# Product blocks of two chunks made by one VectorE instruction, with a ring of four double slots

**Trace summary.** The page is one execution under the profiler, slowest core; times in us unless marked ns, Lnnn a source line. Parts: engine busy times, 40 slices in busy tenths (PEclk is TensorE's granted clock), DMA queues, the critical chain, the costliest instruction groups (busy, mean ns, idle before and its releaser), DMA issues.

```text
span 1221.3 us, 14708 instructions
## 1 busy us (share of the span) xinstructions
PE 1117.0 (91%) x5376; PEld 411.6 (34%) x5376; DVE 1121.7 (92%) x580; ACT 715.5 (59%) x1249; POOL 954.0 (78%) x626
## 2 busy tenths in 40 slices
PE   0168999999999999999999999999999999999997
PEld 0013334333333333333333333333333333333343
DVE  0069999999999999999999999999999999998991
ACT  0026565765766576665756676576657666575761
POOL 7776887888888888888898888888888888837320
PEclk9989999999999999999999999999999999999998
DMA  3464625364553525464362536455362546436000
GB/s 91 128 219 133 204 68 188 100 202 142 158 187 85 181 97 187 143 192 153 121 201 70 184 117 201 142 156 189 82 195 89 184 143 193 152 117 219 1 1 0
DMA packets 67014, 171.49 MB, mean 140 GB/s; under 512 B 14368, under 2 KB 23344, under 8 KB 66944
## 3 DMA queue, kind: packets, MB, share of 16 engines
q1 hardware_dynamic: 49232, 161.87, 37.4%
q0 software_dynamic: 16384, 4.23, 5.8%
q10 hardware_dynamic: 1328, 4.47, 1.0%
HBM read 162.11 MB, written 8.40 MB: 140 GB/s over the span
## 4 chain that ended last, share of the span: by engine, by line
PE 53%; DVE 25%; ACT 9%; issue 8%; DMA 3%; POOL 2%; SPq 0%; DVEq 0%; ACTq 0%
PE acc L443 38%; DVE z L669 23%; PE acc L401 8%; ACT xk L543 5%; PE stage L464 3%; POOL looked_up L303 2%; ACT zs L559 1%; PE acc L416 1%; DMA sq<-x_scratch 1%; DMA x_b<-x_scratch 1%; ACT h L578 1%; DVE zvec L696 1%; PE stage L377 1%; PE stage L471 1%; ACT xk L537 0%
## 5 line engine op out<-in xcount | busy, mean ns | idle before, releaser
L669 DVE TENSOR_TENSOR z<-x_b,xk 128x2048 f32<-128x2048 f32 (+1 forms) x477 | 1039.3, 2244 | 10.6 <-ACT xk L537 10.4
L443 PE MATMUL acc<-z,w_cin 128*64 128x512 f32 x3764 | 899.1, 595 | 14.9 <-DVE z L669 10.4
L303 POOL DMA_INDIRECT looked_up<-tbl,idx x512 | 489.6, 956 | 148.8 <-issue 144.1
L443 PEld LDWEIGHTS acc<-z,w_cin 128*64 128x64 f32 x3764 | 291.6, 137 | 590.3 <-issue 557.6
L543 ACT ACTIVATE xk<-acc 32x512 f32<-32x512 f32 x512 | 288.8, 564 | 76.4 <-DVE z L669 69.9
L319 POOL TENSOR_TENSOR zp<-x_b,rep 128x2048 f32<-128x2048 f32 x60 | 272.9, 4573 | 15.4 <-PE acc L401 5.2
L537 ACT ACTIVATE xk<-acc 64x512 f32<-64x512 f32 x256 | 145.9, 570 | 209.1 <-PE acc L416 81.5
L332 POOL TENSOR_TENSOR zp<-x_b,xk_pool 128x2048 f32<-128x2048 f32 (+1 forms) x48 | 191.1, 3982 | 70.7 <-ACT xk_pool L551 28.6
L559 ACT ACTIVATE zs<-acc 128x512 f32<-128x512 f32 x96 | 104.8, 1128 | 89.6 <-DVE zvec L696 65.3
L443 PE MATMUL acc<-zp,w_cin 128*64 128x512 f32 x332 | 150.3, 592 | 0.0
L551 ACT ACTIVATE xk_pool<-acc 32x512 f32<-32x512 f32 x192 | 113.2, 590 | 2.9
(11 more groups left out here) (24 smaller groups left out, 201.6 us busy)
## 6 DMA issues: line engine op xcount, KB each, us to landing
x_b<-x_scratch SPq DMA_DIRECT2D x248, 512.0 KB, 7.5
rep<-x_scratch SPq DMA_DIRECT2D x32, 512.0 KB, 8.4
looked_up<-tbl,idx POOLq DMA_INDIRECT x512, 2.4
x_scratch<-x_t SPq DMA_DIRECT2D x31, 256.0 KB, 2.4
x_b<-x_scratch ACTq DMA_DIRECT2D x8, 512.0 KB, 14.7
sq<-x_scratch SPq DMA_DIRECT2D x16, 256.0 KB
w_cin<-w SPq DMA_DIRECT2D x2, 512.0 KB, 4.6
wt_s<-wt SPq DMA_DIRECT2D x1, 512.0 KB, 6.2
```

The lines of the kernel that those rows point to most:

```text
L303: pool.indirect_dma_start(out=looked_up[:, g % 2, m * D:(m + 1) * D], out_offset=None, in_=tables[m], in_offset=bass.IndirectOffsetOnAxis( ...
L443: last = nc.tensor.matmul(to[H * c:H * (c + 1)], w_cin[:, layer - 1, k], rows_of((s, j, c), u), start=(k == 0), stop=(k == KT - 1))
L669: nc.vector.tensor_tensor(block_at((s, j, c))[:, 0:last], x0_b[:, at, 0:last, c], xk[:, 2 * arr + c].unsqueeze(1).to_broadcast([P, last, N ...
```

**Old kernel.**

| what | us |
|---|---|
| median of three runs (lowest, highest) | 1221.29 (1219.85, 1223.13) |
| profiled execution: its time, its span | 1223.06, 1221.3 |
| TensorE matmul busy | 1117.0 (91%) |
| VectorE busy | 1121.7 (92%) |
| GpSimd busy | 954.0 (78%) |
| ScalarE busy | 715.5 (59%) |
| VectorE busy in the stretch 400 to 600 us | 199.92 |
| TensorE waiting for the tower's first relu (L578), 16 times | 19.1 |
| VectorE waiting for the first group's first `xk` tiles, at 73.87 us | 4.76 |
| GpSimd's last lookup starts | 1067.4 |

**Reference program.**

```python
x0 = xk = e                                   # (2048, 32, 16), rows of 32 tables
for W in (W0, W1, W2):                        # (32, hk, 64)
    xk = relu(einsum('bmd,bhd,mhk->bkd', x0, xk, W))
    outs.append(sum(xk, axis=2))
h = concatenate([outs..., dense_ctx], axis=1) # (2048, 208)
y = relu(relu(h @ W_top1 + b1) @ W_top2 + b2) @ W_top3
```

**Modification.** VectorE makes the blocks of both chunks of a pair in one instruction (128x4096) where it makes both, so it waits for both `xk` tiles of an arrangement, and a tile's slot counts as free when the pair is done. The ring of seven blocks becomes four slots of two blocks each. In half steps the last pair is two instructions. For group 0 the squares are taken by ScalarE from the transposed rows in PSUM and contracted at the start of the first layer; the load by chunk of group 0 is left out, and for the others it goes into `x0_t` and no longer waits for the squares of the group before. The relu of the tower's first layer (`h1_out`) stands ahead of `square` and the next step's tiles on ScalarE. Sizes are written per group (all are 128), and the scratch for GpSimd's DMA descriptors is halved.

```diff
-ZR = 7
+ZR = 4
-        sq = sb("sq", [P, N])
-        x0_b = sb("x0_b", [P, HALVES, T, 2, N])
+        x0_b = sb("x0_b", [P, HALVES, T, 2 * N])
-        z = sb("z", [P, ZR, T, N])
+        z = sb("z", [P, ZR, T, 2 * N])
+        w_sq_first = sb("w_sq_first", [P, CHUNKS, H])
+        sq_first = zs[:].rearrange("p b q -> p (b q)")
...
             def layer0(g, p):
...
+                if g == 0:
+                    pe.wait_ge(sq_ready, 1)
+                    for c in range(2):
+                        nc.tensor.matmul(
+                            to[H * c:H * (c + 1)], w_sq_first[:, 2 * p + c], sq_first[:, 0:cols(0)], start=True, stop=False)
...
             layer0(0, 0)
-            squares(0)
...
             def square(g):
-                act.wait_ge(x0_by_chunk, DMA * (g + 1))
-                nc.scalar.activation(sq[:], sq[:], ACT.Square).then_inc(sq_ready, 1)
+                n = cols(g)
+                if g == 0:
+                    nc.scalar.activation(sq_first[:, 0:n], stage[:, 0:n], ACT.Square).then_inc(sq_ready, 1)
+                else:
+                    act.wait_ge(x0_by_chunk, DMA * g)
+                    nc.scalar.activation(x0_t[:, 0:n], x0_t[:, 0:n], ACT.Square).then_inc(sq_ready, 1)
             def slot_free(s, arr, c):
                 if s > 0:
-                    last = (s - 1, 2 + arr, c)
-                    act.wait_ge(z_ready, z_counts[last if last in dve_made else (s - 1, arr, c)])
+                    pool_makes_it = (arr, c) == (1, 1) and s - 1 in POOL_STEPS
+                    act.wait_ge(z_ready, z_counts[s - 1, arr if pool_makes_it else 2 + arr])
             def xk_tiles(s):
...
-                    if p == 0:
-                        act.wait_ge(squares_done, g + 1)
+                    if g > 0 and p == 0:
+                        act.wait_ge(squares_done, g)
                     else:
-                        act.wait_ge(blocks_used, used[g, 1, "l0"])
+                        act.wait_ge(blocks_used, used[g, p, "l0"])
...
                 xk_tiles(4 * g + 2)
                 take(g, 1, 0)
+                if g > 0:
+                    h1_out(g - 1)
                 if g + 1 < G:
                     square(g + 1)
                 xk_tiles(4 * g + 3)
                 take(g, 1, 1)
-                if g > 0:
-                    h1_out(g - 1)
...
-            def products(s, j, c):
+            def products(s, j):
...
-                    dve.wait_ge(xk_ready, 4 * s + 2 * arr + c + 1)
-                room((s, j, c))
-                last = T // 2 if (s, j, c) in pool_made else T
-                nc.vector.tensor_tensor(
-                    block_at((s, j, c))[:, 0:last], x0_b[:, at, 0:last, c],
-                    xk[:, 2 * arr + c].unsqueeze(1).to_broadcast([P, last, N]), ALU.mult,
-                ).then_inc(z_ready, 1)
+                    dve.wait_ge(xk_ready, 4 * s + 2 * arr + 2)
+                room((s, j))
+                if j == 3 and s in HALF_STEPS:
+                    parts = [(slice(0, T // 2), 2), (slice(T // 2, T), 1)]
+                else:
+                    parts = [(slice(0, T), 1 if j == 3 and s in POOL_STEPS else 2)]
+                for ts, chunks in parts:
+                    nc.vector.tensor_tensor(
+                        pair_at((s, j))[:, ts, 0:chunks * n].rearrange("p t (c n) -> p t c n", n=n),
+                        x0_b[:, at, ts, 0:chunks * n].rearrange("p t (c n) -> p t c n", n=n),
+                        xk[:, 2 * arr:2 * arr + chunks, 0:n].unsqueeze(1).to_broadcast([P, ts.stop - ts.start, chunks, n]),
+                        ALU.mult,
+                    ).then_inc(z_ready, 1)
...
-    nc = bacc.Bacc("TRN2", target_bir_lowering=False, num_devices=1, dynamic_dma_scratch_size=8192)
+    nc = bacc.Bacc("TRN2", target_bir_lowering=False, num_devices=1, dynamic_dma_scratch_size=4096)
```

More of the change, by code:

```diff
@@ L13 @@
 B, M, D, H = 2048, 32, 16, 64
-G = B // P
+SIZES = [P] * (B // P)
+G = len(SIZES)
+FIRST = [sum(SIZES[:g]) for g in range(G)]
 N = 512
@@ L135, in build @@
                 if s == 0 and j % 2 == 0:
-                    for c in range(2):
-                        dve_made[0, j // 2, "l0", c] = len(dve_made) + 1
-                    for part in range(T if j == 0 else 2):
+                    dve_made[0, j // 2, "l0"] = len(dve_made) + 1
+                    for t in range(T):
                         z_count += 1
[L140 to L145, removed]
+                        z_counts[0, j // 2, "l0", t] = z_count
+                dve_made[s, j] = len(dve_made) + 1
+                z_count += 2 if j == 3 and s in HALF_STEPS else 1
+                z_counts[s, j] = z_count
         for g in range(G):
@@ L163, in build, with group_of, pair_at @@
                 used[g + 1, 1, "l0"] = len(used) + 1
-        dve_used = [used[b[:-1]] for b in dve_made]
+        dve_used = [used[b] for b in dve_made]
         pool_used = [used[b[:-1]] for b in pool_made]
         COPY_STEPS = sorted(POOL_STEPS + HALF_STEPS)
-        def block_at(b):
+        def group_of(b):
+            return b[0] if b[2] == "l0" else b[0] // 4
+        def pair_at(b):
             return z[:, (dve_made[b] - 1) % ZR]
         def pool_block_at(b):
-            return zp[:, (pool_made[b] - 1) % PR]
+            return zp[:, (pool_made[b] - 1) % PR, :, 0:cols(group_of(b))]
         def rows_of(b, t):
-            if b not in pool_made or b in dve_made and t < T // 2:
-                return block_at(b)[:, t]
-            return pool_block_at(b)[:, t]
+            if b in pool_made and not (b[0] in HALF_STEPS and b[2] != "l0" and t < T // 2):
+                return pool_block_at(b)[:, t]
+            return of_chunk(pair_at(b[:-1])[:, t], group_of(b), b[-1])
         def half_of(g, p, i):
@@ L189, in pool_copy, with cols, of_chunk, of_x0 @@
             return COPY_STEPS.index(s) + 1
+        def cols(g):
+            return DC * SIZES[g]
+        def of_chunk(rows, g, c):
+            return rows[..., c * cols(g):(c + 1) * cols(g)]
+        def of_x0(g, first, dims):
+            start = x0_dram[g % 2, first:first + 1]
+            return bass.AP(start.tensor, start.offset, dims)
         def x0_copy(g, copy):
-            return x0_dram[g % 2, M * copy:M * (copy + 1)].rearrange("m pr c n -> (m pr c) n")
+            n = cols(g)
+            return of_x0(g, copy * M * CHUNKS * n, [[n, P], [1, n]]), x0_t[:, 0:n]
         def rep_copy(g, p):
-            first = x0_dram[g % 2, 19, p:p + 1]
-            src = bass.AP(first.tensor, first.offset, [[ROW, M], [4 * ROW, 4], [1, 2 * N]])
-            return rep[:, p].rearrange("p c n -> p (c n)"), src
+            n, row = cols(g), CHUNKS * cols(g)
+            return rep[:, p, 0:2 * n], of_x0(g, 19 * row + 2 * p * n, [[row, M], [4 * row, 4], [1, 2 * n]])
         def chunk_copy(g):
-            first = x0_dram[g % 2, 0]
-            return sq[:], bass.AP(first.tensor, first.offset, [[N, CHUNKS], [ROW, M], [1, N]])
+            n, row = cols(g), CHUNKS * cols(g)
+            return x0_t[:, 0:n], of_x0(g, 0, [[n, CHUNKS], [row, M], [1, n]])
         def row_copy(g, p, i, t):
+            n, row = cols(g), CHUNKS * cols(g)
             at, loads = half_of(g, p, i)
-            first = x0_dram[g % 2, T * i + t, p:p + 1]
-            src = bass.AP(first.tensor, first.offset, [[ROW, M], [0, 4], [1, 2 * N]])
-            return x0_b[:, at, t].rearrange("p c n -> p (c n)"), src
+            src = of_x0(g, (T * i + t) * row + 2 * p * n, [[row, M], [0, 4], [1, 2 * n]])
+            return x0_b[:, at, t, 0:2 * n], src
         block = ctx.enter_context(nc.Block())
@@ L258, in front @@
                 if g >= 2:
-                    sp.wait_ge(x0_by_chunk, DMA * (g - 1))
+                    if g >= 3:
+                        sp.wait_ge(x0_by_chunk, DMA * (g - 2))
                     for p in range(PAIRS):
@@ L331, in last_block @@
                 room((s, 3, 1))
+                n = cols(s // 4)
                 nc.gpsimd.tensor_tensor(
-                    pool_block_at((s, 3, 1))[:, first:T], x0_b[:, at, first:T, 1],
-                    xk_pool[:, pool_copy(s) % 2].unsqueeze(1).to_broadcast([P, T - first, N]), ALU.mult,
+                    pool_block_at((s, 3, 1))[:, first:T], of_chunk(x0_b[:, at, first:T], s // 4, 1),
+                    xk_pool[:, pool_copy(s) % 2, 0:n].unsqueeze(1).to_broadcast([P, T - first, n]), ALU.mult,
                 ).then_inc(zp_ready, 1)
@@ L374, in transposes @@
                     pe.wait_ge(y_ready, g - 2)
-                by_coord = looked_up[:, g % 2].rearrange("p (mc q) -> p q mc", q=DC)
+                r = SIZES[g]
+                by_coord = looked_up[0:r, g % 2].rearrange("p (mc q) -> p q mc", q=DC)
                 for q in range(DC):
-                    last = nc.tensor.transpose(stage[:, q * P:(q + 1) * P], by_coord[:, q], ident[:])
+                    last = nc.tensor.transpose(stage[:, q * r:(q + 1) * r], by_coord[:, q], ident[0:r, 0:r])
                 last.then_inc(x0_transposed, 1)
```

(85 more changed lines are left out.)

88 lines of the change are left out of this document (41 added, 47 removed).

**After the run.** Run time went up by 0.98%.

The changed kernel takes 1232.7 us (median of four runs, 1231.4 to 1235.5) against 1222.2 us of the kernel before beside it: a ratio of 1.0098, interval 1.0079 to 1.0118. It is 10.5 us slower, where 1216 us was forecast. The profiled execution has a span of 1230.1 us against 1221.3.

A forecast was written before the change was run, and what follows sets the result against it. The prediction took VectorE, GpSimd and TensorE as full at once, with GpSimd's load holding a steady state that hardly moves. From 1221.3 us it took 2.5, 1.5 and 1 us off: 1216 us, range 1207 to 1225.

The forecast's parts named there:

- GpSimd's load: GpSimd in the steady groups: little slack, lookups and blocks nearly fill its time, so it holds the period.
- sum of 1,100 us: GpSimd's lookups (about 512 x 1.24 us) plus blocks (272.9 + 191.1 us), against a last lookup at 1,067 us.
- the fixed part of one block: VectorE, steady groups: each merge saves at most about 0.065 us; thirteen merges per group give about 0.85 us.
- refill gaps: VectorE idles about 0.4 us for refilled tiles at two step changes per group without a sum between: 0.8 us.
- The sum of the forecast: Whole kernel: 1221.3 - 2.5 - 1.5 - 1 = 1216 us.
- the start: First layer to first tiles: squares out of the way and one 256 KB load fewer gain 2 to 3 us.
- the wait that was to shrink: VectorE's 4.76 us wait between first layer and first tiles, where the squares would no longer stand in between.
- the end: Last two groups, without lookups: two relu waits of TensorE lost, a gain of 1 to 2 us.
- The rival named in the prediction: Refill bubbles at all four step changes, plus the ring: 0.5 us net per group, 1229 us; slower had chance 0.16.

**Why the prediction was wrong.**

**The main cause.** The change also halved the scratch for GpSimd's DMA descriptors, from 8192 to 4096, to make room for the larger ring. With 4096, GpSimd stands still once per group, before the 29th lookup: 3.1 us from lookup to lookup in place of 1.25 in most groups (4.1 at most), 16 times. GpSimd already filled a group's 69.55 us with lookups and blocks. In the trace before, between the following two rows, its longest idle time is 0.31 us:

```profile
609.39 2.38 POOL L332 TENSOR_TENSOR zp<-x_b,xk_pool 128x1024 f32<-128x1024 f32 x1 [0.29 <-DMA x_b<-x_scratch]
678.94 2.37 POOL L332 TENSOR_TENSOR zp<-x_b,xk_pool 128x1024 f32<-128x1024 f32 x1 [0.29 <-DMA x_b<-x_scratch]
```

So its round became about 71.4 us, and the whole kernel followed. With that one number changed in the kernel before, it took 1243.6 us instead of 1221.3 (ratio 1.0191, interval 1.0168 to 1.0214). With a scratch of 7936 in the changed kernel (and a few small tiles laid elsewhere to make room), it took 1208.2 us instead of 1232.7, which is faster than before (ratio 0.9901, interval 0.9874 to 0.9928). So halving the scratch cost 22 to 25 us in either kernel, and the rest of the change gained 11 to 13 us with either scratch.

**The step that failed.** The prediction read GpSimd's load right, as nearly full and as what would hold the period. (Its sum of 1,100 us is rough: it also holds the blocks that GpSimd makes after the last lookup at 1,067 us.) But it took that load as unchanged by the change. The halved scratch stood in the diff and was put at nothing, without a reason, although GpSimd issues all 512 lookups. The missing term was about 1.9 us at the start (the first transposes began at 46.0 us instead of 44.1), and some 1.5 us in each of twelve groups (71.35 us from add to add instead of 69.90).

**The steady state without that** came out as forecast. The prediction let each merge save the fixed part of one block, 0.065 us, and lose about as much again in waits for refilled tiles, so that the steady groups would hardly move. A pair took 4.33 us against 2 x 2.20, so 0.07 us saved. The refill gaps are 0.34 us, twice per group (0.4 forecast). With the large scratch the period was 69.72 us, 0.2 us less than before. The sum of the forecast takes 1 us more off, for which the prediction names no term.

**Start and end were undersized.** The prediction gave the start 2 to 3 us, for the squares that no longer stand ahead of the first tiles and for one 256 KB load less. It gained 4.6 us even with its first stop (VectorE's first sum at 106.67 us instead of 111.25), but not in the wait that was to shrink. VectorE's wait for the first `xk` tiles, before and after:

```profile
73.87 8.88 DVE L669 TENSOR_TENSOR z<-x_b,xk 128x2048 f32<-128x2048 f32 x4 [4.76 <-ACT xk L537]
68.86 4.42 DVE L715 TENSOR_TENSOR z<-x_b,xk 128x4096 f32<-128x4096 f32 x1 [4.85 <-ACT xk L572]
```

A pair waits for two tiles; with two instructions in place of the pair, the wait was 2.43 us with the small scratch and 3.24 with the large. What came sooner were the first group's rows: VectorE's last product of the first layer ended at 64.02 us instead of 69.10, more than one load was thought to give; why was not tested. For the end the prediction took 1 to 2 us, two waits of TensorE for the tower's first relu, which it had read as 1.2 us per group. In the last two groups before, these waits were 2.65 and 2.44 us; after the change they are gone, and VectorE's wait for the last sum over coordinates is 6.65 us instead of 11.64. In the steady groups the wait only moved to the tower's second relu (TensorE's waits, us in total, times, longest, before and after):

```profile
PE stage L464 <- ACT h L578: 19.1, 16, 2.7
PE stage L499 <- ACT h L627: 25.6, 14, 2.2
```

The end, from the add at 1029.99 us on, took 200.1 us instead of 204.2, a gain of 4 with one stop of GpSimd in it. Sum by the profiles: -4.6 + 12 x 1.45 - 4.0 = +8.8 us, as the spans say (1230.1 - 1221.3). With the large scratch the start gained 5.9, the twelve groups 2.2 and the end 8.8 us (1221.3 - 1204.4 = 16.9), so the forecast of 1216 us would have been too high by about 8 us without the stops.

**The rival named in the prediction** (refill gaps at all four step changes, and waits for the ring, 1229 us) is not what happened, though its time lies near the measured one. The gaps came at two step changes per group, and VectorE waited for TensorE to free blocks in a few groups only, 0.47 us at most. With the pair instruction undone and the small scratch kept, the kernel still took 1229.3 us.

**How the stop reaches the end.** VectorE shows the loss in three small adds that end just after a block of GpSimd, in one steady group 3.17 us instead of 1.38. They met such a block before the change too; over twelve groups they came to 36.4 us instead of 20.7, which is 15.7 of the 17.5 us that these groups lost. That is the place, not the root: with the adds 4.3 us earlier they took 0.9 us, the period was 69.3 us for four groups while GpSimd's own round was 71.1, and then 71.1 us with TensorE waiting for GpSimd's blocks (16.6 us, in a wait that wasn't there before); that kernel took 1225.8 us. The Trainium skill, "SBUF — State Buffer", in the section "SBUF: two separate sides", says of a VectorE operation with both inputs in SBUF and a GpSimd operation that reads SBUF that whichever starts first holds the port pair that they share for its whole instruction, and the other is blocked. The trace agrees: in every group in which an add met a GpSimd block under way (12 before, 13 after), the adds ended 0.78 us after that block, while the products, with one input in PSUM, kept their 4.33 us.

**What stays open.** Two lookups fewer per group took only 11 us off (1221.4 us), not the 27 expected: GpSimd then had idle time, but its blocks met the adds at other moments, up to 4.61 us. So the period is not the longest round alone; the position of the two engines against each other counts too. What starts and ends a stop was not shown either: with 30 lookups per group it came every 30, again before the 29th of the group, so it isn't a plain count of 32. The Trainium skill, "DMA: Bandwidth & Descriptors", in the section on SWDGE, HWDGE and iDMA, says that GpSimd appends its descriptors to rings in a reserved part of SBUF; the stops at 4096 and none at 7936 or 8192 would fit a ring that has too little room, but no run here looked into it, nor into what ties the stop to one place in the group.

**What to carry to other kernels.**

Read every line of a diff against the fullest engines, the build parameters too: memory taken from the descriptor scratch was paid here by the engine that issues the lookups, 22 to 25 us for halving it. Where three engines have nearly the same round, as here, look at what is added to each: the saving on VectorE gave 0.2 us per group, while 1.85 us added to GpSimd lengthened the round by 1.4 to 1.5. Price a wait by its size where it will be saved and not by its mean: the two relu waits of the last groups were twice the mean. When an instruction gets longer on one engine, look for what it waits for on another: the wait is the place, and a run that moves it tells whether it is the cause.

**What was not expected of the hardware.**

- A scratch of 4096 for descriptors made GpSimd stand still 2.1 to 2.5 us (3.4 at most) once per group of 32 lookups; 7936 and 8192 showed no such stop.
- A VectorE add on 64x128 values in SBUF, some 0.3 us by itself, lasted up to 3.19 us beside a GpSimd block in the changed kernel, and up to 5.31 us with the adds moved earlier.
- Joining two 128x2048 products into one of 128x4096 saved 0.07 us, and the first joined product, which waits for two tiles, started 1.4 us later. With the large scratch the kernel took 1204.0 us without the pair instruction (ratio to before 0.9848, interval 0.9823 to 0.9872) and 1208.2 us with it; the traces account for 1.6 us of that.
